# One skipped branch of VectorE becomes four, one a head

## What was changed

The one branch around all four heads becomes four branches that test the same register, one a head; each adds its head's mask at its own end, where all four masks were added at the end of the body before. An untaken branch raises `others` by a quarter, and the last one raises `edges`. Since `ww` is now written while later heads still need scratch, the scratch `dst_rows` and `part` moves out of `pT["C"]` into `o2` and `c2`. No other engine's code is changed.

```diff
-        dst_rows, part = pT["C"][:, 0, 0], pT["C"][:, 1]
+        dst_rows, part = o2[:, 0, :], c2[:]
...
                         has_others = dve.value_load(beyond_flag[0:1, 0:1])
-                        with dve.If(has_others):
-                            dve.wait_ge(sem("C", "lr_ready"), nth("C", "lr_ready", at, 1))
-                            dve.wait_ge(sem("C", "s_sum"), nth("C", "s_sum", at, H2 * NT))
-                            dve.sem_inc(wait_carried, 1)
-                            n = 0
-                            for h in range(H2):
+                        n = 0
+                        for h in range(H2):
+                            with dve.If(has_others):
+                                if h == 0:
+                                    dve.wait_ge(sem("C", "lr_ready"), nth("C", "lr_ready", at, 1))
+                                    dve.wait_ge(sem("C", "s_sum"), nth("C", "s_sum", at, H2 * NT))
+                                    dve.sem_inc(wait_carried, 1)
                                 for t in range(TYPES):
                                     if n > 0:
                                         dve.wait_ge(sem("C", "others"), nth("C", "others", at, n))
                                         dve.sem_inc(wait_carried, 1)
                                     for r in range(4):
                                         V.stream_shuffle(dst_rows[HD * r:HD * (r + 1), :], lr[HD * (h % 2):HD * (h % 2 + 1), :],
...
-                            dve.wait_ge(sem("C", "others"), nth("C", "others", at, n))
-                            for h in range(H2):
+                                dve.wait_ge(sem("C", "others"), nth("C", "others", at, n))
                                 for u in range(NT):
                                     V.tensor_tensor(ww[:, h, u, :], uu[:, h, u, :], mask["C"][:, u, :], ALU.add).then_inc(sem("C", "others"), 1)
-                            n += H2 * NT
-                            assert n == OTHERS
-                            dve.wait_ge(sem("C", "others"), nth("C", "others", at, OTHERS))
-                            dve.sem_inc(sem("C", "edges"), 1)
-                        with dve.Else():
-                            dve.sem_inc(sem("C", "others"), OTHERS)
-                            dve.sem_inc(sem("C", "edges"), 1)
+                                n += NT
+                                assert n == OTHERS // H2 * (h + 1)
+                                if h == H2 - 1:
+                                    dve.wait_ge(sem("C", "others"), nth("C", "others", at, OTHERS))
+                                    dve.sem_inc(sem("C", "edges"), 1)
+                            with dve.Else():
+                                dve.sem_inc(sem("C", "others"), OTHERS // H2)
+                                if h == H2 - 1:
+                                    dve.sem_inc(sem("C", "edges"), 1)
```

More of the change, by code:

```diff
@@ L813, in go @@
                                         V.stream_shuffle(dst_rows[HD * r:HD * (r + 1), :], lr[HD * (h % 2):HD * (h % 2 + 1), :],
-                                                         [2 * TYPES * (h // 2) + t] * HD)\
-                                            .then_inc(sem("C", "others"), 1)
+                                                         [2 * TYPES * (h // 2) + t] * HD).then_inc(sem("C", "others"), 1)
                                     V.tensor_scalar(other[:], adji["C"][:], float(t + 1), None, ALU.is_equal).then_inc(sem("C", "others"), 1)
```

## The computation

```python
_a = jax.random.uniform(...) < _pij
adj = _a.astype(jnp.int32)
...
weight = jnp.zeros(...)
for t in range(n_types):                       # 5 types
    mask = (node_adj == t + 1).astype(h.dtype)[:, None]
    weight = weight + mask * (e_src[:, :, t, :, None] + e_dst[:, :, t, None, :])
weight = jax.nn.leaky_relu(weight, negative_slope=0.01)
weight = jnp.where(node_adj[:, None] == 0, NEG, weight)
attention = jax.nn.softmax(weight, axis=-1)
```

## The kernel as it stood

| | |
|---|---|
| median of 3 runs | 4342.36 us (4334.1 to 4343.22) |
| the profiled execution's own time | 4343.85 us |
| its span in the trace | 4342.1 us, 103198 instructions |
| granted clock of TensorE | 0.98 |
| TensorE busy | 4155.1 us (96%) |
| VectorE busy | 3410.6 us (79%) |
| ScalarE busy | 2802.9 us (65%) |
| GpSimd busy | 1025.8 us (24%) |
| chain that ended last | PE 69%, DVE 14%, issue 10%, ACT 4% |
| instruction fetch, queues q8 and q14 | 4.33 MB and 3.92 MB |

### Profiler output for the unedited kernel

One profiled execution on the slowest core, in us unless ns is written; L12 is line 12 of the kernel. 1 busy time (PEld: TensorE's weight loads), 2 busy tenths in 40 slices (PEclk: granted clock), 3 DMA queues, 4 the chain that ended last, 5 costly groups with the idle time before them and its releaser, 6 DMA issues.

```text
span 4342.1 us, 103198 instructions
## 1 busy us (share of the span) xinstructions
PE 4155.1 (96%) x27658; PEld 3235.6 (75%) x27658; DVE 3410.6 (79%) x13896; ACT 2802.9 (65%) x8326; POOL 1025.8 (24%) x974
## 2 busy tenths in 40 slices
PE   5899999999999999999999999999999999999976
PEld 4677777777777777777777777777777777777754
DVE  2588888888888888888888888888888888878863
ACT  2466766766766666666666666666676676666653
POOL 1222222222222222222222222222222222222210
PEclk7899999999999999999999999999999999999996
DMA  2010110110110110110110110110110110011000
GB/s 82 28 33 21 33 36 22 33 36 21 33 36 21 34 36 21 34 36 22 35 34 21 35 34 21 36 33 22 35 33 22 36 34 27 30 34 33 23 17 7
DMA packets 126374, 132.45 MB, mean 31 GB/s; under 512 B 7744, under 2 KB 124480, under 8 KB 125504
## 3 DMA queue, kind: packets, MB, share of 16 engines
q1 hardware_dynamic: 125632, 124.20, 8.9%
HBM read 107.40 MB, written 16.78 MB: 29 GB/s over the span
## 4 chain that ended last, share of the span: by engine, by line
PE 69%; DVE 14%; issue 10%; ACT 4%; DVEq 1%; POOL 1%; DMA 0%; SPq 0%; ACTq 0%; POOLq 0%
PE bank_B L478 24%; PE bank_A L478 14%; PE bank_D L478 11%; PE bank_C L478 6%; PE bank_D L577 4%; PE bank_A L577 3%; DVE pT_C L796 3%; DVE pr_D L780 2%; PE bank_C L577 1%; PE bank_B L518 1%; ACT pr_D L437 1%; DVE pr_C L845 1%; DVE pr_A L780 1%; PE bank_D L518 1%; DVE st_B L724 1%
## 5 line engine op out<-in xcount | busy, mean ns | idle before, releaser
L437 ACT ACTIVATE pr_A<-pr_A,nmax_A 128x256 f32<-128x256 f32 x1024 | 509.0, 505 | 2.3 <-DVE nmax_A L780 2.3
L437 ACT ACTIVATE pr_D<-pr_D,nmax_D 128x256 f32<-128x256 f32 x1024 | 507.4, 502 | 4.5 <-DVE nmax_D L780 4.5
L478 PE MATMUL bank_B<-hT_B,w_s 128*128 128x256 f32 x2048 | 493.6, 384 | 0.0
L780 DVE CUSTOM_DVE_ANT_0 pr_A<-bank_A,mask_A 128x256 f32<-128x256 f32 x1024 | 381.2, 419 | 142.5 <-PE bank_A L478 142.5
L478 PE MATMUL bank_B<-w_s,ffT 128*128 128x256 f32 x2048 | 490.1, 382 | 0.4 <-DVE ffT L877 0.4
L478 PEld LDWEIGHTS bank_B<-w_s,ffT 128*128 128x128 f32 x2048 | 379.0, 190 | 77.1 <-issue 25.4
L780 DVE CUSTOM_DVE_ANT_0 pr_D<-bank_D,mask_D 128x256 f32<-128x256 f32 x1024 | 379.8, 417 | 69.6 <-PE bank_D L478 36.3
L478 PEld LDWEIGHTS bank_B<-hT_B,w_s 128*128 128x128 f32 x2048 | 371.1, 191 | 62.1 <-issue 21.5
L442 ACT ACTIVATE pT_A<-bank_A 128x512 f32<-128x512 f32 x512 | 297.0, 594 | 184.2 <-PE bank_A L577 177.9
L442 ACT ACTIVATE pT_D<-bank_D 128x512 f32<-128x512 f32 x512 | 302.2, 590 | 91.7 <-PE bank_D L577 91.7
L437 ACT ACTIVATE pr_C<-pr_C,nmax_C 128x256 f32<-128x256 f32 x512 | 255.2, 502 | 154.1 <-DVE nmax_C L845 153.0
(11 more groups left out here) (165 smaller groups left out, 9745.6 us busy)
## 6 DMA issues: line engine op xcount, KB each, us to landing
adji_A<-adj SPq DMA_DIRECT2D x64, 256.0 KB, 2.8
xin_A<-x SPq DMA_DIRECT2D x64, 256.0 KB, 3.0
adji_B<-adj SPq DMA_DIRECT2D x64, 256.0 KB, 3.7
xin_B<-x SPq DMA_DIRECT2D x64, 256.0 KB, 3.7
adji_C<-adj SPq DMA_DIRECT2D x64, 256.0 KB, 3.9
adji_D<-adj SPq DMA_DIRECT2D x64, 256.0 KB, 3.9
out<-xo SPq DMA_DIRECT2D x64, 256.0 KB, 2.2
w_s<-w SPq DMA_DIRECT2D x2, 1024.0 KB, 8.2
```

The source lines that it names most:

```text
L437: nc.scalar.activation(pr[s][:, h % GROUP, t, :], pr[s][:, h % GROUP, t, :], ACT.Exp, scale=-1.0, bias=nmax[s][:, h, t:t + 1], accum_out=r ...
L478: return nc.tensor.matmul(o, lhsT, rhs, start=start, stop=stop, **k)
L780: V.tensor_tensor_reduce(pr[s][:, h % GROUP, t, :], b[h % 2][:, t, :], mask[s][:, t, :], -1.0, HUGE, ALU.add, ALU.min, nmax[s][:, h, t:t + ...
```

## Measured

The kernel now needs 4.0% more time.

The kernel after takes 4513.41 us (median of 4 runs, 4511.91 to 4516.41) against 4341.09 us before in the same comparison: 172 us slower, a ratio of 1.040 (95% interval 1.0387 to 1.0412). The forecast was 4322 us.

A forecast was written before the change was run, and what follows sets the result against it. TensorE was taken to bound the kernel, busy 4155.1 of 4342.1 us. Some 20 us of its 23.2 us wait behind `ctxT_A` would go, the rest of VectorE's pause being absorbed: 4342 - 20 = 4322 us, range 4290 to 4380.

The forecast's parts named there:

- the moved scratch costs nothing: Scratch moved out of `pT["C"]`: touched only in the branch body, which is never entered, so it costs nothing.
- VectorE's pause is the fetch of the code at a far jump's target: VectorE behind the branch: nearly all of the 2.57 us a graph is the target's code fetch, little the flag and compare.
- most of four short hops would land in code already there: VectorE's four branches: most targets already there or on their way, pauses together 1 to 2 us instead of 2.57.
- some 20 of 23.2 us of TensorE's waiting for `ctxT_A` could be won: TensorE behind the `ctxT_A` step: it waits 23.2 us over the span, of which the change takes some 20 us.
- each of the four jumps might fetch anew: Strongest way to slower: pause up to 9.6 us, 2.5 us a graph on the path, 4502 us; chance of slower 0.25.

## Afterwards

### Why the prediction was wrong

**The main cause of the outcome.** VectorE fetches its instructions in blocks of 128 (packets of 8192 bytes, 64 bytes an instruction). One jump over 343 instructions that aren't needed fetches one block, the one it lands in: 64 pauses in 64 graphs, 2.57 us each. Four hops of some 90 instructions over the same code pass through every block on the way, and each block after the next one is a new fetch of about 2.2 us: 111 pauses. VectorE's pause ahead of its step `ctxT_A` grew from 156.9 to 281.1 us. What counts is the part beyond the slack. TensorE's idle time before the output projection that reads `ctxT_A` went from 3.0 to 116.8 us. With the idle time came longer stretches at the lower clock: TensorE was busy 208.7 us at that level in place of 129.9, and half of these 78.8 us, some 39 us, is most of the 47.8 us by which its busy time grew. Idle and busy time together make the 168 us by which the span grew. With the same four branches over short bodies (hops of some 22 instructions), and all code 40 instructions further along, the kernel took 4337.6 us; with bodies twice as long it took 4880.7 us.

**That the moved scratch costs nothing, since the branch is never entered.** Right. With the scratch moved alone the kernel took 4341.6 us against 4342.3.

**That VectorE's pause is the fetch of the code at a far jump's target.** Right. The next instruction comes some 1.8 us after the start of a new instruction packet, and with one branch over a body twice as long the time from the flag's load to `ctxT_A` stayed at 3.60 us (3.61 before). The Trainium skill (Runtime: NRT & Kernel Launch, Instruction fetch mechanics) has a taken branch out of the two blocks held wait for a fetch; the trace agrees in kind, with 2.8 to 3.0 us from the branch to the next instruction. The same section of the Trainium skill gives blocks of 16 KiB, and says that prefetch is purely sequential. The full packets here are 8192 bytes, and the pauses in the loop fit blocks of that size and not of twice that; the measurement decides.

**That most of four short hops would land in code already there, and the pause would fall from 2.57 to 1 to 2 us.** This is the step that failed first. The block ahead is there only if there was time to fetch it. The first edge crossed was free, the ones behind it, 0.3 us later, were not: 111 / 64 = 1.7 of the four hops paid about 2.2 us each, and the pause rose to 4.53 us. The length of one hop, 0.7 of a block, is not what counts; the four stand behind one another and walk through 2.85 blocks.

**That some 20 of 23.2 us of TensorE's waiting for `ctxT_A` could be won.** Also wrong, and it would have been wrong even with no fetch at all. The 23.2 us were the wait of weight loads (PEld), which overlap products still running; the products themselves were idle 3.0 us in that place over the whole run. With VectorE's pause removed altogether the kernel won 6 us (ratio 0.9987, 0.9977 to 0.9996), or up to 14 by an estimate that takes off the loop's turn, 14 times 0.6 us longer in that run.

**That each of the four jumps might fetch anew, 7 us more a graph, of which over half is absorbed: 4502 us.** The figure is 11 us from the measured one by luck, as two errors cancel. Not each jump fetches: the time from the flag's load to `ctxT_A` grew by 1.87 us a graph (3.61 to 5.48), not by 7. And nothing like half is absorbed. The products that TensorE still had to do (those of stage B) already hid the whole pause of before, and what came on top went through nearly in full: 113.8 / 64 = 1.8 us of idle time a graph, with the clock behind it. Where each hop is longer than a block, fetches at nearly each jump do occur: with doubled bodies 208 of 256 hops paused, and the time was 4881 us.

### What to carry to other kernels

Code that VectorE skips should be skipped in one jump. Its length made no difference to the pause (343 or some 670 instructions), but several short jumps in a row paid for every block that they walked through, and only the first edge was free. Before a pause of an engine is shortened, look at the engine that bounds the kernel: idle time of its products (not of its weight loads) just behind the pause is all there is to win, while what was added beyond that slack was paid nearly in full here. And where a change of code length moves the time, look at the loop's turn.

### What the runs showed of the hardware that was not expected

Where a loop's code lies in its blocks is worth 39 us here. With short bodies the loop's turn had two pauses behind one another, 5.1 us in place of 2.4 to 3.0, and 40 more instructions in the set-up took the kernel from 4376.4 to 4337.6 us. Some 25 us of that lie in the stretches with the turn.

In the kernel after, taken from one flag's load to the next, TensorE was idle 2.8 us in each of the first two places of the loop, and the records show the lower clock there for 2.2 and 2.4 us (means). In the third place, where the second pause falls only behind `ctxT_A`, it was idle 1.9 us, and the clock did not fall.
